# Second cross attention: zero blocks of the values kept on chip, three key store buffers instead of two

**Trace summary.** How to read it: one execution, slowest core, us unless ns; L and a number is a source line. 1 busy time by engine, 2 the same in 40 slices (tenths; PEclk the granted TensorE clock), 3 DMA queues, 4 the chain that set the end, 5 groups by cost and what they waited for, 6 DMA issues and landing times. The chain is left out here.

```text
span 2804.9 us, 46131 instructions
## 1 busy us (share of the span) xinstructions
PE 2392.8 (85%) x14822; PEld 1987.3 (71%) x14830; DVE 1716.1 (61%) x3849; ACT 1485.5 (53%) x3054; POOL 1096.4 (39%) x1553
## 2 busy tenths in 40 slices
PE   5999999999984899898998474999995688989558
PEld 3778878787874788888887353999994576767434
DVE  2555555555554666666666663566655587878576
ACT  3444444444443666656665453444442686777565
POOL 0222232322231444444444265777772654444200
PEclk9999999999997899999999796999997899999869
DMA  3000000000001000000000465677665433233100
GB/s 113 20 12 12 14 19 11 7 19 11 7 1 41 20 1 19 19 19 19 19 19 1 164 207 187 184 202 190 192 177 137 128 91 88 64 74 107 64 1 30
DMA packets 123517, 189.90 MB, mean 68 GB/s; under 512 B 18260, under 2 KB 66644, under 8 KB 121748
## 3 DMA queue, kind: packets, MB, share of 16 engines
q1 hardware_dynamic: 111272, 160.67, 18.9%
q0 software_dynamic: 10992, 25.96, 4.3%
q10 hardware_dynamic: 1152, 2.10, 0.3%
HBM read 142.55 MB, written 46.14 MB: 67 GB/s over the span
## 5 line engine op out<-in xcount | busy, mean ns | idle before, releaser
L435 ACT ACTIVATE x_p<-x_p,x_least 128x1024 f32<-128x1024 f32 x128 | 147.3, 1151 | 307.2 <-DVE x_least L391 307.1
L469 POOL TENSOR_TENSOR x_carry<-x_rtotal 128x1 f32<-128x1 f32 x128 | 24.7, 193 | 559.8 <-DVE x_rtotal L368 559.8
L375 DVE TENSOR_TENSOR x_pT<-pair,x_pT 128x512 fp32r<-128x512 f32 x256 | 164.2, 683 | 122.6 <-ACT x_pT L454 122.6
L2159 PE MATMUL pair<-m_h,e_w 128*128 128x320 f32 x1536 | 230.4, 311 | 1.1 <-DVE m_h L2074 1.1
L2159 PEld LDWEIGHTS pair<-m_h,e_w 128*128 128x128 f32 x1536 | 228.9, 189 | 2.7 <-issue 1.5
L537 PE MATMUL pair<-x_pT,x_v 128*128 128x256 f32 x1536 | 209.6, 293 | 9.2 <-DVE x_pT L375 9.2
L537 PEld LDWEIGHTS pair<-x_pT,x_v 128*128 128x128 f32 x1536 | 194.0, 194 | 26.3 <-issue 18.3
L993 ACT ACTIVATE s_p<-s_p,s_least 128x128 f32<-128x128 f32 (+3 forms) x256 | 143.7, 561 | 123.1 <-DVE s_least L903 123.0
L565 PE MATMUL pair<-x_kT,x_qT 128*128 128x512 f32 x768 | 206.9, 404 | 0.0
L2536 DVE TENSOR_REDUCE z_most<-pair 128x1 f32<-128x1008 f32 x128 | 153.8, 1202 | 82.4 <-PE pair L2646 50.0
L1131 PE MATMUL pair<-s_pT,s_v 128*128 128x256 f32 (+1 forms) x1152 | 158.4, 284 | 47.2 <-DVE s_pT L880 47.2
(11 more groups left out here) (345 smaller groups left out, 6102.2 us busy)
## 6 DMA issues: line engine op xcount, KB each, us to landing
e_raw<-in_L_ffn_w SPq DMA_DIRECT2D x48, 1024.0 KB, 5.7
z_v<-z_vst SPq DMA_DIRECT2D x16, 768.0 KB, 3.6
z_kS<-z_k SPq DMA_DIRECT2D x24, 512.0 KB, 9.9
z_vS<-z_v SPq DMA_DIRECT2D x8, 1536.0 KB, 7.0
f_raw<-in_L_ffn_w SPq DMA_DIRECT2D x2, 4096.0 KB, 13.4
z_qS<-z_q SPq DMA_DIRECT2D x24, 256.0 KB, 4.4
s_wraw<-in_L_ffn_wq SPq DMA_DIRECT2D x9, 512.0 KB, 4.4
x_wq<-in_L_xattn_Wq SPq DMA_DIRECT2D x8, 512.0 KB, 3.6
```

The source lines that it names most:

```text
L375: dve.tensor_tensor(pT[1][:, keys, q * P:(q + 1) * P], TR[j][:, :].rearrange("p (k n) -> p k n", n=P), pT[0][:, keys, q * P:(q + 1) * P].b ...
L435: act.activation(p[n][:, :], p[n][:, :], ACT.Exp, scale=-1.0, bias=least[:, n:n + 1], accum_out=total[:, n:n + 1]).then_inc(s_ex, 1)
L2159: mm = pe.matmul(GU[m % 2][:, j * BANK:j * BANK + CAP], w[x0][:, c, m * P:(m + 1) * P], XS[s][x1][:, c, :], start=(n == 0 and c == 0), sto ...
```

**Timings so far.**

| | before |
|---|---|
| median of 3 runs | 2809.32 us (2807.34 to 2811.43) |
| profiled execution: its time, its span | 2806.77 us, 2804.9 us |
| granted TensorE clock, mean of the span | 0.944 |
| PE busy, 1660 to 1690 us | 18.85 of 30 us |
| POOL busy, 1660 to 1690 us | 25.20 of 30 us |
| ACT busy, 1660 to 1690 us | 18.59 of 30 us |
| DMA share and rate, 1660 to 1690 us | 0.95, 314 GB/s |
| PE busy, 1690 to 1720 us | 3.76 of 30 us |

**Task.**

```python
# x (2, 512, 512), y = ctx_1024 (2, 1024, 256); H = 16 heads of HD = 32, the last DCA = 16 keys are apart
kv_dca = (y_dca @ Wkv_dca + bkv_dca).reshape(b, DCA, 2, H, HD)
k_dca, v_dca = _ln(kv_dca[:, :, 0], kn_dca_w, kn_dca_b), kv_dca[:, :, 1]
q = _ln((x @ Wq + bq).reshape(b, s1, H, HD), qn_w, qn_b)
kv = concatenate([y_main @ Wk + bk, y_main @ Wv + bv], -1).reshape(b, s2, H, 2 * HD)
k, v = _ln(kv[..., :HD], kn_w, kn_b), kv[..., HD:]
ctx = _attn(q, k, v) + _attn(q, k_dca, v_dca)      # a softmax over each group of keys
x = x + tanh(g_xattn[1]) * (ctx @ Wo + bo)
```

**Modification.** The store in device memory holds the values without the zeros, 64 numbers for each head, so a tile is 512 KB in place of 768 KB. The two store buffers are no longer filled with zeros. The zeros are written once into the tiles that the attention reads, by two ScalarE instructions at the start of the query part, and a load of values becomes three transfers that go around the zeros. Each part of the keys gets three store buffers, with a semaphore each, and the waits count by three.

```diff
--- before.py
+++ after.py
@@ -1225,7 +1225,7 @@
         ZNK = S2 // P
         zk = nc.dram_tensor("z_k", (2, ZNG, P, B * S2), F32, kind="Internal").ap()
         zq = nc.dram_tensor("z_q", (2, ZNG, P, T), F32, kind="Internal").ap()
-        zv = nc.dram_tensor("z_v", (ZNG, B, P, ZNK, ZNG // 2 * 6 * ZHD), F32, kind="Internal").ap()
+        zv = nc.dram_tensor("z_v", (ZNG, B, P, ZNK, ZHPG * 2 * ZHD), F32, kind="Internal").ap()
         TLAG = 3
 
         s_cw, s_wl = sem("z_cw"), sem("z_wl")
@@ -1233,7 +1233,9 @@
             sem(f"zf_{n}") for n in ("sq", "var", "dev", "rd", "nrm", "vh", "vl", "ft", "fh", "fl", "dx")]
         s_xlo = sem("zf_xlo")
         s_vst = [sem(f"zf_vst{i}") for i in range(2)]
-        s_st = [sem(f"zf_st{i}") for i in range(2)]
+        KSLOTS = 3
+        s_st = [sem(f"zf_st{i}") for i in range(KSLOTS)]
+        KSTORES = [16 * 2 * len(range(i, NC_T, KSLOTS)) for i in range(KSLOTS)]
         attention_sems, attention_counts = attention
         s_pj, s_add, s_wh, s_wi = attention_sems[12:]
         PJ0, ADD0, WH0, WI0 = attention_counts[12:]
@@ -1292,9 +1294,9 @@
             sq = [sb(f"z_sq{i}", [P, NH, HD]) for i in range(2)]
             tt = [sb(f"z_tt{i}", [P, NG, P]) for i in range(2)]
             kt = [sb(f"z_kt{i}", [P, NH, HD]) for i in range(4)]
-            vst = [sb(f"z_vst{i}", [P, NG * PAIR, 6, HD], F32R) for i in range(2)]
-            sthi = [sb(f"z_sthi{i}", [P, NG, P], F32R) for i in range(2)]
-            stlo = [sb(f"z_stlo{i}", [P, NG, P], F32R) for i in range(2)]
+            vst = [sb(f"z_vst{i}", [P, NH, 2, HD], F32R) for i in range(2)]
+            sthi = [sb(f"z_sthi{i}", [P, NG, P], F32R) for i in range(KSLOTS)]
+            stlo = [sb(f"z_stlo{i}", [P, NG, P], F32R) for i in range(KSLOTS)]
             vt = [sb(f"z_vt{i}", [P, NH, HD]) for i in range(2)]
 
             PJ, FT = banks[2:6], banks[6:8]
@@ -1319,11 +1321,7 @@
 
             def values_parts(i):
 
-                t = vst[i][:, :, :, :]
-                return t[:, :, 0:5:4, :], t[:, :, 1:6:4, :]
-
-            def pairs_of(x):
-                return x[:, :, :].rearrange("p (i h) d -> p i h d", h=2)
+                return vst[i][:, :, 0, :], vst[i][:, :, 1, :]
 
             def loads(sp):
                 sp.wait_ge(s_const, CONST0)
@@ -1348,11 +1346,11 @@
                         j = n % 2
                         sp.wait_ge(s_vl, n + 1)
                         sp.dma_start(zv[:, n // NK, :, n % NK, :].rearrange("j p d -> p j d"),
-                                     vst[j][:, :, :, :].rearrange("p (j i) k d -> p j (i k d)", j=NG).bitcast(F32)).then_inc(s_vst[j], 16)
+                                     vst[j][:, :, :, :].rearrange("p (j h) x d -> p j (h x d)", j=NG).bitcast(F32)).then_inc(s_vst[j], 16)
                     u = s - TLAG - 1
                     if u >= B:
                         n = u - B
-                        i = n % 2
+                        i = n % KSLOTS
                         sp.wait_ge(s_fl, n + 1)
                         sp.dma_start(zk[0, :, :, n * P:(n + 1) * P].rearrange("j p t -> p j t"), sthi[i][:, :, :].bitcast(F32)).then_inc(s_st[i], 16)
                         sp.dma_start(zk[1, :, :, n * P:(n + 1) * P].rearrange("j p t -> p j t"), stlo[i][:, :, :].bitcast(F32)).then_inc(s_st[i], 16)
@@ -1430,12 +1428,6 @@
 
             def scalar(act, s):
                 u = s
-                if u == B:
-                    act.wait_ge(s_pj, PJ0 + index[(B - 1, "v")] + 1)
-                    for i in range(2):
-                        flat = vst[i][:, :, :, :].rearrange("p i k d -> p (i k d)")
-                        act.activation(flat, scrap[:, 63:64].to_broadcast(list(flat.shape)), ACT.Copy).then_inc(s_wh, 1)
-                    act.wait_ge(s_wh, WH0 + 8)
                 if u < len(units):
                     if u >= 2:
                         act.wait_ge(s_var, u - 1)
@@ -1446,7 +1438,7 @@
                         act.wait_ge(s_add, ADD0 + index[(u, "v")] + 1)
                         if n >= 2:
                             act.wait_ge(s_vst[n % 2], 16 * (n // 2))
-                        act.activation(values_parts(n % 2)[0], pairs_of(vt[n % 2]), ACT.Copy).then_inc(s_vh, 1)
+                        act.activation(values_parts(n % 2)[0], vt[n % 2][:, :, :], ACT.Copy).then_inc(s_vh, 1)
                 u = s - 1
                 if 0 <= u < len(units):
                     act.wait_ge(s_var, u + 1)
@@ -1465,11 +1457,12 @@
                                        bias=nw[:, k + 1:k + 2]).then_inc(s_fh, 1)
                         return
                     n = u - B
-                    i = n % 2
+                    i = n % KSLOTS
                     keys = P - DCA if last_tile(u) else P
                     if n >= 2:
                         act.wait_ge(s_fl, n - 1)
-                        act.wait_ge(s_st[i], 16 * 2 * (n // 2))
+                    if n >= KSLOTS:
+                        act.wait_ge(s_st[i], 16 * 2 * (n // KSLOTS))
                     hi = sthi[i][:, :, :]
                     act.activation(tt[u % 2][:, :, 0:keys], src[:, :, 0:keys], ACT.Identity, scale=nw[:, k:k + 1], bias=nw[:, k + 1:k + 2])
                     if keys < P:
@@ -1496,14 +1489,14 @@
                         n = u - B
                         hi, lo = values_parts(n % 2)
                         pool.wait_ge(s_vh, n + 1)
-                        pool.tensor_tensor(lo, pairs_of(vt[n % 2]), hi.bitcast(F32), ALU.subtract).then_inc(s_vl, 1)
+                        pool.tensor_tensor(lo, vt[n % 2][:, :, :], hi.bitcast(F32), ALU.subtract).then_inc(s_vl, 1)
                     u = s - TLAG - 1
                     if B <= u < len(units):
                         n = u - B
-                        i = n % 2
+                        i = n % KSLOTS
                         pool.wait_ge(s_fh, u + 1)
-                        if n >= 2:
-                            pool.wait_ge(s_st[i], 16 * 2 * (n // 2))
+                        if n >= KSLOTS:
+                            pool.wait_ge(s_st[i], 16 * 2 * (n // KSLOTS))
                         pool.tensor_tensor(stlo[i][:, :, :], tt[u % 2][:, :, :], sthi[i][:, :, :].bitcast(F32), ALU.subtract).then_inc(s_fl, 1)
 
             def tensor(pe, s):
@@ -1584,8 +1577,9 @@
 
             def stored(engine):
                 for i in range(2):
-                    engine.wait_ge(s_st[i], 16 * NC_T)
                     engine.wait_ge(s_vst[i], 16 * NC_T // 2)
+                for i in range(KSLOTS):
+                    engine.wait_ge(s_st[i], KSTORES[i])
 
             def gpsimd(pool):
                 kv["POOL"](pool)
@@ -2262,7 +2256,7 @@
             s_ld = [sem(f"z_ld{b}") for b in range(B)]
             s_w = sem("z_w")
             s_qst = [s_vst[0], s_vst[1], s_st[0], s_st[1]]
-            QST0 = [16 * NC_T // 2] * 2 + [16 * 2 * NC_T // 2] * 2
+            QST0 = [16 * NC_T // 2] * 2 + KSTORES[0:2]
 
             s_sc, s_sm, s_ex, s_rt, s_pn, s_tr, s_th, s_tl, s_ov, s_oa, s_wo, s_wd = attention_sems[:12]
             SC0, SM0, EX0, RT0, PN0, TR0, TH0, TL0, OV0, OA0, WO0, WD0 = attention_counts[:12]
@@ -2308,7 +2302,13 @@
 
             def load_values(sp, j, b):
                 src = zv[j, b] if isinstance(j, int) else zv[bass.ds(j, 1), b, :, :, :].rearrange("o p k d -> (o p) k d")
-                sp.dma_start(vS[b][:, :, :, :].rearrange("p k i d -> p k (i d)").bitcast(F32), src).then_inc(s_ld[b], 16)
+                src, dst = src.rearrange("p k d -> p (k d)"), vS[b][:, :, :, :].rearrange("p k i d -> p (k i d)").bitcast(F32)
+                part, unit, between = 2 * HD, 6 * HD, NK * PAIR - 1
+                whole, sent = NK * PAIR * unit, NK * HPG * part
+                sp.dma_start(dst[:, 0:part], src[:, 0:part]).then_inc(s_ld[b], 16)
+                sp.dma_start(dst[:, 2 * part:2 * part + between * unit].rearrange("p (n d) -> p n d", d=unit)[:, :, 0:2 * part],
+                             src[:, part:sent - part].rearrange("p (n d) -> p n d", d=2 * part)).then_inc(s_ld[b], 16)
+                sp.dma_start(dst[:, whole - part:whole], src[:, sent - part:]).then_inc(s_ld[b], 16)
 
             def load_out(sp, j):
                 for i in range(PAIR):
@@ -2338,7 +2338,7 @@
                 centre(head_columns(bq[:, :]), wmean[:, KC * NH:], None)
                 dve.tensor_scalar(tbo[:, :], tbo[:, :], tgate[:, 1:2], None, ALU.mult).then_inc(s_cw, 1)
 
-            CW0, WH1, XL0 = 1 + VC + 1, 8, B
+            CW0, WH1, XL0 = 1 + VC + 1, B + 4, B
 
             def inner_add(dve, k):
                 for t in range(k * QT, (k + 1) * QT):
@@ -2409,6 +2409,9 @@
 
             def front_scalar_tiles(act):
                 inner_root(act, 0)
+                for b in range(B):
+                    between = vS[b][:, :, :, 2 * HD:4 * HD].rearrange("p k i d -> p (k i) d")
+                    act.activation(between, scrap[:, 63:64].unsqueeze(2).to_broadcast(list(between.shape)), ACT.Copy)
                 for s in range(STEPS):
```

(2 more changed lines are left out.)

**Forecast.** The key/value part's end lies on the path: the first expert weights are issued only after the last key store lands. Savings of 5, 2 and 2 us, additions hidden: 2809.3 - 9 = 2800.3 us, range 2795.5 to 2805.5.

**After the run.** The kernel needs nearly the same time, 0.29% less.

| | before | after |
|---|---|---|
| median of 20 runs | 2809.09 us (2805.49 to 2813.26) | 2801.22 us (2797.97 to 2810.94) |
| span of the profiled execution | 2804.9 us | 2796.7 us |
| granted TensorE clock, mean | 0.944 | 0.944 |

The ratio is 0.9971, 95% interval 0.9964 to 0.9977: the kernel became 7.9 us faster.

The account below looks back on a forecast made before the run.

Parts of the forecast that it names:

- tail: Last four key tiles of the key/value part: last subtraction ends near 1697 in place of 1702.5, about 5 us saved.
- middle: Key/value part, dense DMA traffic: value stores shrink from 768 to 512 KB, counted as 2 us saved.
- start: Key/value part's opening: ScalarE's two zero fills, 2.84 us, go and value-store waits shorten; about 2 us reaches the routing.
- GpSimd's three passes: Key/value part: about 1.05, 1.29 and 1.29 us a tile, said to nearly fill the period already, limiting savings to 2 us.
- shorter waits for value stores: Key/value part: four waits, 3.8 us, get shorter; with the removed zero fills, about 2 us reaches the routing.
- What was added: Two zero fills, some 1 us each, in ScalarE's 4.17 us idle stretch, and value loads in 512-byte pieces: all hidden.
- The value loads in small pieces: Loads ahead of attention, 7.0 us to landing, break into 512-byte pieces; some 30 us before each turn hides them.
- The way to slower: Value loads stretch past 40 us, six attention turns wait about 6 us each, kernel near 2836 us; slower given 0.05.

**Why the prediction was right in its sum, and where its terms were off.**

The main cause: ScalarE waits less for store buffers in the stretch that makes keys and values, whose end releases the experts' first weights. Its waits for key stores fell from 13.5 us to 2.7, and with those for value stores from 17.3 in all to 8.1. The stretch took 109.36 and 108.66 us in two traces before, 99.66 and 99.95 after, 9.2 us less on average. The timed gain, 7.9 us, has an interval of 6.5 to 10.1 us (0.23% to 0.36% of 2809), which holds it.

The prediction said 2800.3 us, from a tail 5 us shorter, a middle 2 us shorter, 2 us from the start, and nothing lost elsewhere. Measured: 2801.22 us.

- The tail, the last four key tiles, from the last value subtraction to the last key subtraction: 15.0 us before, 9.85 after, 5.1 saved where 5 was forecast by following the tiles with a wait for the store three tiles back. Its cause is in the main the third buffer, as forecast: with that alone the tail took 11.06 us, with the smaller values alone 14.12.
- The middle, from the first scaling of a key tile on ScalarE to the tail, was the step that was mis-sized: 54.3 us on average before, 50.3 after, 4.0 saved, not 2 (3.4 to 4.6 by the pair of traces). The prediction took GpSimd's three passes as nearly filling a tile's time. Before the change they did not: GpSimd was busy 33.02 of 41 us of it, and 34.32 of 37 after. It too stood still: ahead of its first pass it waited 5.9 us and then 1.4, leaving out one wait of 7.1 us that both have. The timeline shows one of these waits right behind ScalarE's wait for a value store; another, of 1.60 us, stands behind value products that ran for the most part at a granted clock of 0.50, so the stores account for a part of them and not for all.
- The prediction costed the two parts of the change as savings that add up. Whether they do is open. With the third buffer alone the waits for value stores grew from 3.8 to 8.5 us; with the smaller values alone key stores were still waited for, 11.3 us: each left waits in the other buffer. Over the whole stretch the buffer alone gave 3.6 us, the smaller values alone 3.9, both 9.2, which is 1.7 more than their sum. But each part alone has one trace, two traces of the kernel before lie 0.7 us apart, and about 1 us of the buffer-alone trace may be lost to the clock: six value products early in the middle took 2.70 us there, for the most part at a granted clock of 0.50, and 1.5 to 1.6 us in five of the other six traces. By the times the two parts gave 3.4 and 3.5 us, both together 7.9, with the interval above. So a gain beyond the sum is not shown.
- The start, up to the first of the routing's products, with the two early zero fills gone: 1.6 us saved, and 1.2 of it came back when fills of the same size were put in again. But the routing behind it took 0.8 us longer, so 0.8 of the 2 us that were to reach the routing's end did. The same fills put in again lengthened the whole stretch by only 0.3 to 0.6 us. The prediction also counted here on shorter waits for value stores, 3.8 us in four waits. Only one of the four, 1.26 us, lies in the start, and it fell to 0.36; the other three lie in the middle, and the waits there grew from 2.5 to 5.0 us.
- A term was missed: the landing of the last stores. From the last key subtraction to the load of the first expert weights it took 7.0 us before and 7.8 after; with the third buffer alone it took 7.7, with the smaller values alone 7.3. The last key tiles follow each other faster (the stores of the last two were issued 4.8 us apart before and 2.1 after), so that their stores may land on top of each other. That is what the timing of those stores suggests; no run isolates it.
- What was added is hidden, as forecast: the new fills took 1.99 us and left ScalarE 2.28 us of idle time behind them. The value loads in small pieces delayed nothing: in the second pair of traces the turns of attention took 429.6 us before and after. The way to slower, loads stretched past 40 us, did not come: the large transfer landed in a median of 5.5 us, and no transfer of a value load took more than 16.9.

So the sum came out by luck in part: errors cancelled. The middle gave 2 us more than forecast; the start kept 0.8 us where 2 were forecast, and the landing cost 0.8 us that were not.

The shorter landing of a value store fits an estimate by a rule of the Trainium skill. The page "DMA: Bandwidth & Descriptors", section "Anatomy of one DMA — SWDGE (gpsimd) path", gives for DMAs issued by GpSimd about 2 us plus the bytes at 436 GB/s, which makes an estimate of 3.8 us for 768 KB and 3.2 for 512 KB. Here, on the sync queue, two traces before show medians of 3.6 and 3.8 us, and two traces of the changed kernel 3.0 in both: 0.6 to 0.8 us less where the estimate is 0.6 less.

**What to carry to other kernels.**

Where two kinds of store share the DMA engines, and one engine waits for the buffers of both, look at both waits before costing a new buffer: with a third buffer for the keys alone, more than half of the wait that it saved came back as a wait for value stores. A tail that drains a pipeline is costed by following its few tiles, with the wait for the slot that comes round; that term came out within 0.2 us. And trace both kernels twice before explaining 1 to 3 us of one trace: here the second pair of traces showed a loss of 2.9 us far from the change not to be its own, and the point at which the clock rose moved a stretch by about 1 us.

**What the runs showed that was not expected.**

The routing's 24 products went slower whenever the stretch ahead of them got shorter by 1.6 us. They took 7.08, 7.29 and 7.29 us with the old start (twice the kernel before, once the buffer alone), but 7.84, 8.09 and 8.08 with the short one (twice the changed kernel, once the values alone); with the fills put back, 7.27. The granted clock of the windows that hold them, in the kernel before (first row) and in the changed one (second):

```profile
core 0: us, PE busy (x) PEld busy (x) DVE busy (x) ACT busy (x) POOL busy (x), PEclk, DMA share, GB/s
1612.00:1620.00 8.00, 7.16 (x26) 2.93 (x27) 0.77 (x2) 0.61 (x2) 1.93 (x2) 0.79 0.32 117
...
1609.00:1617.60 8.60, 7.86 (x25) 3.06 (x26) 0.69 (x1) 0.59 (x1) 1.84 (x2) 0.69 0.22 74
```

In both traces the clock stood at its lower level (0.50, read in steps of a quarter us) for the first part of the products and at the higher one for the rest. The lower level lasted 3.0 us of the products before and 4.7 after; over all seven traces it was 3.0 to 3.4 us where they took 7.1 to 7.3, and 4.7 to 5.2 where they took 7.8 to 8.1. With the time at the lower level counted as half, every trace comes to 5.5 to 5.6 us, so the clock accounts for the difference. It took back about half of what each of the three short starts had saved. The idle time of TensorE just ahead does not decide it: it was 4.97 us before and 4.36 after, but also 4.35 with the fills put back. Why the clock rose later behind a short start, no run isolates.

The sync queue was held up too while it issued stores: the issue of a key store's low part took a median of 999 ns before and 976 with the third buffer alone, but 558 in the changed kernel, 556 with the smaller values alone and 562 with the fills put back. It goes with the smaller value stores, and neither with the third buffer nor with the fills.
